# The scan's inputs made by ScalarE from token rows repeated over 32 partitions, in place of TensorE outer products of split halves

### What does this kernel compute?

```python
xc = silu(conv(...))                          # (4, 1024, 256)
A  = -exp(clip(A_log, -5, 2))                 # (256, 32)
Bm = xc @ B_w.T + B_b                         # (4, 1024, 32)
Cm = xc @ C_w.T + C_b
def step(s, t):                               # s: (4, 256, 32), 1024 steps in order
    x_t, b_t, c_t = t
    s = clip(s * A + b_t[:, None, :] * x_t[:, :, None], -10, 10)
    return s, sum(c_t[:, None, :] * s, axis=-1)
# experts, twice: all 8 are computed, the best two of each token are added
h   = relu(einsum('nd,edh->neh', xf, w1) + b1)
out = einsum('ne,ned->nd', comb, einsum('neh,ehd->ned', h, w2) + b2)
```

### Which lines change?

VectorE's addition reads the input from a ring of eight slots in SBUF. ScalarE fills the ring, one activation for each scan step: the token's row of x, which a DMA has repeated over the 32 partitions of its batch, is copied with a scale of one value per partition, B of that step. The first part stores x and B once, whole; the splitting into halves and the transposes of B go away. ScalarE's `step` gets 64 calls `u(s)`, TensorE's loses its 32, and the orders of TensorE, VectorE, ScalarE and GpSimd are rearranged around them (two stretches of that are shown).

```diff
...
-        xs_dram = scratch("xs_dram", (2, B, L, D))
-        bs_dram = scratch("bs_dram", (SPLITS, B, L, N_STATE))
+        xs_dram = scratch("xs_dram", (B, L, D))
+        b_dram = scratch("b_dram", (B, N_STATE, L))
...
-        xrows = sb("xrows", [P, 2, USTEPS, D], f32r)
-        brows = sb("brows", [P, GROUPS_U * USTEPS, B, N_STATE], f32r)
+        xrep = sb("xrep", [P, XSLOTS, USTEPS, D])
...
-                wait_apart(bc_copied, 2 * (b + 1))
-                for j in range(STRIPES):
-                    sp.dma_start(g["c_dram"][b, :, LS * j:LS * (j + 1)], c_stripes[N_STATE * j:N_STATE * (j + 1)]).then_inc(c_out, 16)
-                wait_apart(blo_done, b + 1)
-                wait_apart(bhi_done, b + 1)
-                for s, tile in enumerate((bhi, bhi, blo, blo)):
-                    sp.dma_start(g["bs_dram"][s, b].rearrange("(i p) n -> p i n", p=P), tile[:].bitcast(f32)).then_inc(bs_out, 16)
+                for place, tile, made, stored in ((g["b_dram"], b_stripes, 1, b_out), (g["c_dram"], c_stripes, 2, c_out)):
+                    wait_apart(bc_copied, 2 * b + made)
+                    for j in range(STRIPES):
+                        sp.dma_start(place[b, :, LS * j:LS * (j + 1)], tile[N_STATE * j:N_STATE * (j + 1)]).then_inc(stored, 16)
                 for half in range(2):
                     tiles = slice(NT // 2 * half, NT // 2 * (half + 1))
-                    wait_apart(lo_done, NT * b + NT // 2 * (half + 1))
-                    wait_apart(hi_done, NT * b + NT // 2 * (half + 1))
-                    for s, tile in enumerate((xhi, xlo)):
-                        sp.dma_start(g["xs_dram"][s, b, LH * half:LH * (half + 1)].rearrange("(i p) d -> p i d", p=P),
-                                     tile[:, tiles].bitcast(f32)).then_inc(xs_out, 16)
+                    wait_apart(xs_done, PAIRS_T * b + PAIRS_T // 2 * (half + 1))
+                    sp.dma_start(g["xs_dram"][b, LH * half:LH * (half + 1)].rearrange("(i p) d -> p i d", p=P), xs[:, tiles]).then_inc(xs_out, 16)
...
-                for i in range(NT):
-                    if i == 0 and b:
-                        dve.wait_ge(xs_out, 64 * b)
-                    dve.wait_ge(hi_done, NT * b + i + 1)
-                    dve.tensor_tensor(xlo[:, i, :], BACK[i % 3][:, 0:D], xhi[:, i, :].bitcast(f32), ALU.subtract).then_inc(lo_done, 1)
...
                 if b:
-                    act.wait_ge(xs_out, 64 * b)
-                for i in range(NT):
-                    act.wait_ge(back_done, NT * b + i + 1)
-                    act.activation(xhi[:, i, :], BACK[i % 3][:, 0:D], ACT.Copy).then_inc(hi_done, 1)
-                    if i == 1:
-                        if b:
-                            act.wait_ge(bs_out, 64 * b)
-                        act.wait_ge(bt_done, b + 1)
-                        act.activation(bhi[:], bt[:], ACT.Copy).then_inc(bhi_done, 1)
+                    act.wait_ge(xs_out, 32 * b)
+                for i in range(PAIRS_T):
+                    act.wait_ge(back_done, PAIRS_T * b + i + 1)
+                    act.activation(xs[:, 2 * i:2 * i + 2].rearrange("p i d -> p (i d)"), BACK[i % 3][:], ACT.Copy).then_inc(xs_done, 1)
...
-                for j in range(2):
-                    sp.dma_start(xrows[32 * q + 2 * B * j:32 * q + 2 * B * (j + 1), half % 2].bitcast(f32),
-                                 g["xs_dram"][:, :, bass.ds(t0 + q * USTEPS, USTEPS), :].rearrange("s b t d -> (s b) t d")
-                                 ).then_inc(x_rows_in[half % 2].sem, 16)
-
-        def load_b_rows(sp, chunk, unit):
+        def load_x_rows(sp, chunk, unit):
 
             t0 = chunk * CT + unit * USTEPS
-            q = unit % GROUPS_U
             for b in range(B):
-                sp.dma_start(brows[32 * q + b:32 * q + ROWS:B, q * USTEPS:(q + 1) * USTEPS, b, :].bitcast(f32),
-                             g["bs_dram"][:, b, bass.ds(t0, USTEPS), :]).then_inc(b_rows_in[q].sem, 16)
+                sp.dma_start(xrep[N_STATE * b:N_STATE * (b + 1), unit % XSLOTS],
+                             g["xs_dram"][b, bass.ds(t0, USTEPS), :].unsqueeze(0).broadcast_to([N_STATE, USTEPS, D])
+                             ).then_inc(x_rows_in[unit % XSLOTS].sem, 16)
+
+        def load_b_steps(sp, chunk, half):
+
+            sp.dma_start(b_steps[:, half], g["b_dram"].rearrange("b n t -> (b n) t")[:, bass.ds(chunk * CT + half * BSTEPS, BSTEPS)]
+                         ).then_inc(b_steps_in[half].sem, 16)
 
         def load_tokens(sp, chunk):
...
                         load_tokens(sp, i)
                         load_gates(sp, i)
 
-                    wait_apart(u_made, u_made.after(i, USTEPS // 2 * (u + 1)))
-                    if u % GROUPS_U == 0 and not first:
-                        half = u // GROUPS_U + 1
-                        load_x_rows(sp, i + half // HALVES, half % HALVES)
-                    load_b_rows(sp, i + (u + GROUPS_U) // UNITS_U, (u + GROUPS_U) % UNITS_U)
+                    wait_apart(u_made, u_made.after(i, USTEPS * (u + 1)))
+                    load_x_rows(sp, i + (u + XSLOTS) // UNITS_U, (u + XSLOTS) % UNITS_U)
...
+            def scan_input(i, s):
+
+                unit, n = divmod(s, USTEPS)
+                slot = unit % XSLOTS
+                if n == 0:
+                    act.wait_ge(x_rows_in[slot].sem, x_rows_in[slot].after(i, 16 * B * (unit // XSLOTS + 1)))
+                if s % BSTEPS == 0:
+                    act.wait_ge(b_steps_in[s // BSTEPS].sem, b_steps_in[s // BSTEPS].after(i, 16))
+                if not (isinstance(i, int) and i == 0 and s < USLOTS):
+
+                    act.wait_ge(stepped.sem, stepped.after(i, 2 * (s - USLOTS + 1)))
+                act.activation(u_ring[:, s % USLOTS], xrep[:, slot, n], ACT.Copy,
+                               scale=b_steps[:, s // BSTEPS, s % BSTEPS:s % BSTEPS + 1]).then_inc(u_made.sem, 1)
+
...
 
-            ROWS_AFTER = {4: 2, 9: 3, 13: 4}
-            for n in range(2 * KD * B):
-                gates(n)
-                if n == 2:
...
-                    load_x_rows(act, half // HALVES, half % HALVES)
+            def first_inputs():
+                for s in range(CT):
+                    scan_input(0, s)
+                    if s == 7:
+                        act.wait_ge(g["back_in"], BACK_IN)
+                        act.wait_ge(pool_set.sem, POOL_SETS)
+                    for n in range(2 * KD * B):
+                        if s == 8 + n * 7 // 2:
...
@@ -1094,44 +1075,109 @@
                         relu(late, 1, e)
                     return
 
+                u(0)
+                u(1)
+                u(2)
+                u(3)
+                u(4)
+                u(5)
+                u(6)
+                u(7)
                 gelu(late, 1)
+                u(8)
+                u(9)
+                u(10)
+                u(11)
                 gelu(late, 2)
+                u(12)
                 gelu(late, 3)
                 ln_apply(c, FFN1, res, turn, xf_done[0])
...
-            def scan_inputs(i, n):
-
-                unit, first = divmod(n, USTEPS // 2)
-                half, q = divmod(unit, GROUPS_U)
-                if n % (USTEPS // 2 * GROUPS_U) == 0:
-                    pe.wait_ge(x_rows_in[half % 2].sem, x_rows_in[half % 2].after(i, 16 * X_DMAS * (half // 2 + 1)))
-                if first == 0:
-                    pe.wait_ge(b_rows_in[q].sem, b_rows_in[q].after(i, 16 * B * (half + 1)))
-                if not (isinstance(i, int) and i == 0 and n < 2):
-
-                    pe.wait_ge(stepped.sem, stepped.after(i, 4 * (n - 1)))
-                for j in range(2):
-                    tq = (2 * n + j) % USTEPS
-                    last = pe.matmul(U[n % 2][:, j * D:(j + 1) * D], brows[:, q * USTEPS + tq].rearrange("r b n -> r (b n)"),
-                                     xrows[:, half % 2, tq, :], start=True, stop=True)
-                last.then_inc(u_made.sem, 1)
 
             def scan_output(i, oct_):
...
+                y(1)
+                first_layer(c, 0, 3)
                 if_both(acc_set[0], c, 1)
                 tpose_set(late, T_FFN2, xf_done[1])
-                first_layer(c, 0, 3)
-                u(9)
                 second_layer(c, 0, 2)
                 gate(late, 1)
-                u(10)
                 first_layer(c, 0, 4)
...
-                u(20)
+                second_layer(late, 1, 3)
+                first_layer(late, 1, 4)
                 if_both(relued[1], late, F // P * 2)
                 pe.wait_ge(tcopied[T_ATT].sem, tcopied[T_ATT].after(c, 1))
                 features(g["wk"], k_made)
-                second_layer(late, 1, 2)
-                u(21)
-                u(22)
-                first_layer(late, 1, 4)
-                second_layer(late, 1, 3)
-                u(23)
+                second_layer(late, 1, 4)
+                first_layer(late, 1, 5)
+                values()
                 pe.wait_ge(kT_done.sem, kT_done.after(c, 1))
```

(144 more changed lines are left out.)

226 lines of the change are left out of this document (84 added, 142 removed).

### Where does the old version spend its time?

One profiled execution on the slowest core, in us unless ns is written; L12 is line 12 of the kernel. 1 busy time (PEld: TensorE's weight loads), 2 busy tenths in 40 slices (PEclk: granted clock), 3 DMA queues, 4 the chain that ended last, 5 costly groups with the idle time before them and its releaser, 6 DMA issues.

```text
span 1894.3 us, 57377 instructions
## 1 busy us (share of the span) xinstructions
PE 1783.8 (94%) x18024; PEld 1524.7 (80%) x18024; DVE 1583.7 (84%) x5997; ACT 522.2 (28%) x1130; POOL 240.0 (13%) x517
## 2 busy tenths in 40 slices
PE   5748779999999999999999999999999999999997
PEld 3434658888888889888888888898888888888886
DVE  5658978989898999989898989899898989898522
ACT  4532103232222223132322223231313232222322
POOL 1010012020111111020202011111102020111100
PEclk9769879999999999999999999999999999999999
DMA  6943100101010101001010101010100101010000
GB/s 191 318 143 108 28 14 14 28 18 31 21 30 20 25 15 36 15 20 30 15 31 21 30 20 30 14 32 15 30 21 18 29 18 31 21 30 9 1 7 6
DMA packets 103435, 72.65 MB, mean 38 GB/s; under 512 B 65384, under 2 KB 95616, under 8 KB 102656
## 3 DMA queue, kind: packets, MB, share of 16 engines
q1 hardware_dynamic: 101936, 67.56, 12.8%
q10 hardware_dynamic: 1232, 1.58, 0.3%
HBM read 45.50 MB, written 23.59 MB: 36 GB/s over the span
## 4 chain that ended last, share of the span: by engine, by line
PE 82%; DVE 1%; issue 1%; ACT 0%; POOL 0%; DVEq 0%; POOLq 0%; ACTq 0%
PE bank L1275 29%; PE bank L1262 24%; PE bank L1176 6%; PE bank L1191 5%; PE bank L1403 3%; PE bank L1350 3%; PE bank L1209 2%; PE bank L1364 2%; PE bank L1357 1%; PE bank L1337 1%; PE bank L1229 1%; PE bank L1383 1%; PE bank L1414 1%; PE bank L1393 1%; DVE x L1759 0%
## 5 line engine op out<-in xcount | busy, mean ns | idle before, releaser
L1646 DVE CUSTOM_DVE_ANT_0 state<-decayed_state,bank 128x128 f32<-128x128 f32 x2048 | 508.3, 287 | 53.4 <-PE bank L1176 48.0
L1636 DVE TENSOR_TENSOR decayed_state<-state,decay 128x128 f32<-128x128 f32 x2048 | 507.1, 287 | 7.6 <-issue 4.2
L1275 PE MATMUL bank<-f_w_sb,hs_whole 128*128 128x256 f32 x2048 | 486.5, 381 | 1.0 <-ACT hs_whole L1058 1.0
L1275 PEld LDWEIGHTS bank<-f_w_sb,hs_whole 128*128 128x128 f32 x2048 | 372.1, 190 | 49.4 <-ACT hs_whole L1058 5.8
L1058 ACT ACTIVATE hs_whole<-bank,f_b_sb 128x256 f32<-128x256 f32 x512 | 214.6, 471 | 650.2 <-PE bank L1262 650.2
L1176 PE MATMUL bank<-xrows,brows 128*128 128x256 f32 x1024 | 252.8, 336 | 39.4 <-DVE state L1646 23.1
L1176 PEld LDWEIGHTS bank<-xrows,brows 128*128 128x128 f32 x1024 | 170.1, 193 | 81.6 <-issue 46.2
L869 POOL TENSOR_TENSOR m_ve<-m_mv,m_eps 128x2 f32<-128x2 f32 x96 | 20.2, 211 | 1237.0 <-DVE m_mv L1673 1237.0
L1262 PE MATMUL bank<-fT_parts,f_w_hi 128*128 128x256 f32 x1024 | 171.2, 290 | 0.7 <-ACT fT_parts L1028 0.7
L1262 PE MATMUL bank<-late_fT_parts,f_w_hi 128*128 128x256 f32 x1024 | 171.5, 290 | 0.0
L1262 PEld LDWEIGHTS bank<-fT_parts,f_w_hi 128*128 128x128 f32 x1024 | 138.4, 189 | 14.0 <-issue 7.0
(11 more groups left out here) (166 smaller groups left out, 2313.3 us busy)
## 6 DMA issues: line engine op xcount, KB each, us to landing
brows<-bs_dram SPq DMA_DIRECT2D x1020, 2.0 KB
xrows<-xs_dram SPq DMA_DIRECT2D x480, 32.0 KB
xt<-in_x SPq DMA_DIRECT2D x4, 1024.0 KB, 7.5
xn_dram<-xn SPq DMA_DIRECT2D x4, 1024.0 KB, 5.8
xs_dram<-xhi SPq DMA_DIRECT2D x8, 512.0 KB, 4.7
xs_dram<-xlo SPq DMA_DIRECT2D x8, 512.0 KB, 5.2
f_w_sb<-in_f_w SPq DMA_DIRECT2D x2, 2048.0 KB
z_dram<-zT SPq DMA_DIRECT2D x8, 512.0 KB, 3.3
```

The source lines that it names most:

```text
L1275: last = pe.matmul(bank_[:, tile * D:(tile + 1) * D], hs_whole[:, slot, m, tile * P:(tile + 1) * P], w(m), start=(m == 0 and tile == 0 and ...
L1636: dve.tensor_tensor(decayed_state[:, part], state[:, (s - 1) % RING, part], decay[:, part], ALU.mult).then_inc(decayed.sem, 1)
L1646: dve._custom_dve(add_sat, out=state[:, s % RING, part], in0=decayed_state[:, part], in1=U[s // 2 % 2][:, s % 2 * D + h * HALF:s % 2 * D + ...
```

### How long did it take before?

| | before |
|---|---|
| time, median of 3 runs | 1893.89 us (1893.73 to 1894.09) |
| time of the profiled execution | 1896.1 us |
| span of the profile | 1894.3 us |
| TensorE matmuls busy | 1783.8 us (94%) |
| TensorE weight loads busy | 1524.7 us (80%) |
| VectorE busy | 1583.7 us (84%) |
| ScalarE busy | 522.2 us (28%) |
| GpSimd busy | 240.0 us (13%) |
| moved by DMA | 72.65 MB, mean 38 GB/s |

### What was expected?

The prediction took TensorE to set the pace before and VectorE to be the next limit, at about 97.5 us a chunk. Sum: 1893.9 - 69 (steady chunks) - 10 (ahead of the loop) = 1815 us, range 1765 to 1870.

### Faster or slower?

The kernel now needs 2.8% less time.

| | before | after |
|---|---|---|
| time, median | 1893.99 us | 1843.31 us (1830.29 to 1845.13) |
| ratio to before | | 0.9718 (95% interval 0.9663 to 0.9773) |
| span of the profile | 1894.3 us | 1843.3 us |
| TensorE matmuls busy | 1783.8 us | 1693.8 us |
| VectorE busy | 1583.7 us | 1565.0 us |

The account below looks back on a forecast made before the run.

Parts of the forecast that it names:

- 69 us off the steady chunks: Scan loop: chunks fall from 102.8 to about 97.5 us, 5.3 us less each, over 13 full chunks.
- 10 us ahead of them: Ahead of the loop: half of x, most small stores of B and VectorE's splits go away, counted as 10 us.
- the limit that it named for the loop: Steady chunks: VectorE, 93.4 us of work a chunk, comes next after TensorE, which falls to about 87.4 us.
- 15.4 us a chunk: Steady chunks: TensorE's busy time on the 64 scan-input matmuls, 120.0 us of 800, which the change takes off.
- 97.5 us: Steady chunks: expected length with VectorE as next limit, 5.3 us less than 102.8.
- the 7.1 us of idle time that the forecast itself said would stay: VectorE, steady chunks: of 9.4 idle us, only 2.3 waited for inputs; waits for experts and the serial chain stay.
- That the addition would cost the same with its input in SBUF: VectorE's scan addition: 287 ns from PSUM, like the SBUF-only multiplication, so the move should not change it.
- put at 380 ns: ScalarE, loop: each of 64 added activations a chunk costs a like-sized copy's 380 ns, adding 24 us to 28.
- The rows fit as forecast: DMA, loop: repeated x rows, 8 MB a chunk, add some 85 GB/s to 24; the first part moved 234.
- the wait of one reload (16.4 us): Ahead of the loop: the first scan input waited 16.4 us for stored and reloaded rows.
- The forecast's rival: Loop: ScalarE's fixed order holds back a relu TensorE needs; 105 us a chunk, about 1913 us; slower had chance 0.10.
- its falling clock: Loop, within the slower case: TensorE goes idle and its granted clock drops as in the gappy stretch (0.66).

### Why the prediction came out on the right side, and which of its terms were off

The forecast was 1815 us, from 69 us off the steady chunks and 10 us ahead of them; measured were 1843 us, from 16.6 us off the steady chunks, 24 us ahead of the scan, and about 10 us in the first and last chunks and behind them. The side was right, both terms were mis-sized, and the limit that it named for the loop was the wrong one. That the time came out well inside the forecast's range is in part luck: the loop gave a quarter of its term, and what came unforecast ahead of the scan and in the first and last chunks made up for nearly half of what it lacked.

**Main cause of the measured outcome.** Of the 51 us, 24 lie ahead of the scan, where half of the stored bytes of x, the small stores of B and VectorE's splitting went together. With only the old bytes stored again (x twice, four stores of 128-byte rows a batch) the first scan step went from 100.0 back to 124.2 us, where it had been; with only VectorE's subtractions back it came at 108.9. In the loop TensorE lost 7.7 us of work a chunk, and the mean chunk gained 1.3. Matmuls worth 3.4 us came off the stretch from the attention's scores to the last norm's transposes, which ends in a wait for a serial chain and takes 24.0 us without them where it took 23.2 with them, and four of 13 chunks got a stall that costs 4 us more.

**What the outer products were worth.** The forecast took 15.4 us a chunk, from the busy time of their group. Matmuls overlap, and a group's busy time holds time in which its neighbours run too. Start to next start they took 174 ns, 11.1 us a chunk, waits for a bank included; 16 matmuls of the same size, put among the expert layers where nothing waits for them, took 121 ns each and made the part of the chunk outside the attention's stretch 1.9 us longer (76.7 to 78.6), the whole chunk, where nothing disturbed it, 1.6. By 121 ns the 64 were 7.7 us. The Trainium skill, Perfetto Trace Analysis, Identifying the Most-Contended Engine, warns that TensorE's matmul busy share is no good measure of how close it is to its limit, because pipelined instructions look smaller in the trace. That busy time misleads this trace bears out, but the other way round for this group: 15.4 us by busy time against 7.7.

**Where the 7.7 us went.** A chunk without a stall, called undisturbed here, is 100.7 us by the median (100.4 to 102.1), 2.6 shorter. In the stretch from the scores to the last norm's transposes 16 outer products and 12 expert matmuls fewer stand, about 3.4 us at 121 ns, yet it is 0.8 us longer: 4.2 us. Of the remaining 0.9, 0.6 are idle time of TensorE elsewhere (0.7 us a chunk, where it was 0.1). Four of 13 steady chunks take another 4 us, with a stall of 1.9 to 2.7 us among the score matmuls and a longer stretch at the lower clock behind it, which makes the mean 102.0; no other engine explains that stall. What sets the end of that chain is a wait for the tokens of the last norm, through VectorE, GpSimd and ScalarE; spreading the small matmuls with expert work again raised that wait to 4.3 us a chunk and the time to 1898 us. Of the 2.4 us that an undisturbed chunk grew there, 1.1 lie in this stretch and 1.3 behind it, where the clock fell after the wait; six of its 13 steady chunks had the stall.

**VectorE as the next limit.** The forecast held that VectorE, busy 93.4 us a chunk, would set 97.5 us. No term led to that figure: with the 7.1 us of idle time that the forecast itself said would stay the sum is 100.5 us, and an undisturbed chunk took 100.7. With the decay multiplications over half of their columns VectorE was busy 88.7 us a chunk in place of 93.8, and the steady chunks still took 102.5 us and more. All of them had the stall; they averaged 104.0 us, where stalled chunks had taken 104.7, and VectorE's idle time rose from 8.2 to 15.2 us. TensorE's order of work, with the waits of its serial stretch, sets the chunk before and after.

**The addition's operand.** That the addition would cost the same with its input in SBUF held: 287 ns before, 293 after, and 293 too with a sixteenth of the x traffic. The Trainium skill, Perfetto Trace Analysis, Optimizing Scalar/DVE Operations, gives a VectorE instruction about 60 ns of overhead for data in SBUF and about 125 for data in PSUM; with one of the two inputs moved, this trace shows no gain, and the measurement decides.

**ScalarE and the traffic.** The activations were put at 380 ns, by a copy out of PSUM; out of SBUF, with a scale per partition, they took 503 ns. ScalarE came to about half of a chunk as forecast, and the scan waited for it 1.3 us in 800. The rows fit as forecast: with a sixteenth of them loaded the kernel took 1835 us (1831 to 1843, where the changed kernel took 1830 to 1845), and chunks without a stall 100.5 us in place of 100.7.

**Ahead of the scan.** The 10 us were 24. The forecast saw half of x, the small stores of B and VectorE's splitting go, but put 10 us on them, beside the wait of one reload (16.4 us); what changed was the pace of the whole first part, from 21.0 us a batch to 15.1. ScalarE overwrites a tile only when its last store has landed; with the bytes put back it waited for that 4.4, 7.3 and 13.6 us in the last three batches, and nothing of the 24 us was left. Before the change no engine shows such a wait: there TensorE, ScalarE and VectorE waited for one another about the PSUM banks, and the stores landed meanwhile. So this exchange taken off alone gains nothing, and the bytes taken off alone, by that trace, little, which no run tests. VectorE's subtractions alone, put back, cost 8.9 us; a wait in their place 3.0. What the splitting of B cost no run shows.

**The way to a slower kernel.** The forecast's rival, ScalarE's order holding back TensorE, didn't show; its falling clock did, for 7.6 us in a mean chunk. With few rows loaded, chunks with 3.4 and with 6.8 us of it differed by 0.3 us, as the slow work fills a wait that is there anyway. Where the clock fell behind that wait, with the small matmuls spread, eight expert matmuls took 3.58 us in place of 1.89. What the whole slow stretch costs no run here shows.

**Open.** What the stall among the score matmuls waits for. In the loop it comes always behind the same instruction; in the chunk ahead of the loop, whose instructions stand apart, it came behind the 116th of the 128 in four runs. 4 of 13 steady chunks had it, and 3, 7 and 4 in three more runs of the same loop that differ only ahead of the scan, so one run's count says little. With little traffic it was 1 and with the small matmuls spread 6; beyond that spread lie 13 of 13 with less VectorE work, in a single run, and none in the two runs with 16 matmuls more.

### What carries over to other kernels?

Price matmuls that are taken away by the distance from one start to the next, or by adding some of the same size where nothing waits, and not by their group's busy time. Work that fills a serial stretch can be worth nothing when it is taken off there: measure the stretch's length and what waits at its end, and count only what lies outside. Test the engine that is to be the next limit by relieving it, and compare chunks with a stall only with others that have it. Where two costs go at once, put each back alone: they needn't add, as either can hide the other.

### What did the runs show of the hardware that was not expected?

- Granted clock: at the higher level for 1526 us on end before; after, it falls once or twice a chunk for 3.4 to 6.8 us, behind 3 us of matmuls of 17 columns without larger ones between them or behind the stalls among the scores. With the small matmuls spread it fell behind an idle wait of 4.3 us. With 12 matmuls of 256 columns put between the small ones it still fell, for 6.3 us a chunk on average.
- A TensorE stall of 1.9 to 2.7 us with no semaphore to explain it, behind the 110th of 128 score matmuls each time in the loop, and in 3 to 7 of 13 chunks from run to run of the same loop.
- Less work on VectorE (223 in place of 289 ns for 128 instructions a chunk) came with a kernel 25 us slower (one run), with that stall in every steady chunk.
